# A four-layer network on one core: the delta stage in six families of array-tile products, closing and first norm as one stage

## The chip, the cores and the metric

The kernel runs on one core of a Trainium2 chip. The metric is the device time of one execution in microseconds (us), the median of several.

## What is computed

The input is x, two sequences (B = 2) of L = 2048 tokens with D = 128 channels, fp32. Four layers follow one another, each with a residual sum and a layer norm: a delta-rule attention, a top-1 mixture of experts, a linear attention, a top-2 mixture of experts. The change touches the first layer. It has H = 4 heads with keys of DK = 16 and values of DV = 32; q and k are normalised, beta is a sigmoid, and a state S is carried over the tokens:

```python
def step(S, xs):
    qc, kc, vc, bc = xs
    kb = kc * bc[:, None]
    A = jnp.tril(kb @ kc.T, -1)
    U = solve_triangular(eye + A, vc * bc[:, None] - kb @ S, lower=True)
    o = qc @ S + jnp.tril(qc @ kc.T) @ U
    return (S + kc.T @ U, o)
...
rms = o * jax.lax.rsqrt(jnp.mean(o * o, axis=-1, keepdims=True) + NORM_EPS)
out = rms * norm_w * (g * jax.nn.sigmoid(g))
return out.reshape(B, L, H * dvh) @ Wo
...
x = _layernorm(x + _L0_attn_ref(x, ...), axis=-1)
```

## The kernel before

The stages follow one another; within one, each engine has its own instruction list and waits on semaphores. Tokens are cut into 32 blocks of 128 (16 per sequence, PER), each block into NC = 4 chunks of CH = 32.

`stage_project` (L104) handles 8 groups of four blocks: convolution on VectorE (L356, L359), the projections on TensorE, the norms of q and k by a guess on VectorE (L369) and Newton steps on POOL (L95 to L101), the scaled kqn (L377), its transpose kqT, and the scores within a chunk. `stage_invert` (L411) inverts the triangular factors of half-chunks into tinv.

`stage_delta` (L510) goes through 16 steps t; a step handles block t of both sequences, so 8 pairs bh of sequence and head, and four chunks c. On TensorE a step has, in the order written in the loop over t:

- `first` (L584, 32 matmuls into psY), `across` (L602, 32 into psZ), `second` (L584, 32 into psY): they apply the inverse of a chunk, in two halves, to values and keys; ScalarE copies psY to y (L676) and psZ to zz (L678), VectorE subtracts to uw (L714).
- `per_chunk` (L624, L627, L630, 96 matmuls into psC): the products of keys, scores and uw that need no state. ScalarE copies the part that is added later to `on` (L683), VectorE makes the transfer matrix mt (L724) and the effective queries qe (L727).
- `scan(t - 1, c)`, c = 0 to 3, between the others: 8 matmuls mt x S into psS (L642), and 8 qe x S into psO (L650). VectorE adds psS and `on` to the next state S (L694), at the end of the step psO and `on` to the outputs oT (L698), which lie channel-major.

In a matmul the row place in the array follows from the partitions of the operands, the column place from those of the output: `row(c)` and `key(c)` begin at 32c, the output of L642 at `row(h)`:

```python
mm = nc.tensor.matmul(psS[row(h), b], mt[key(h), c, b], S[key(h), c, b], start=True, stop=True)
```

SP loads vk_now, gk_now and kq_now of the next step (L554 to L560), each behind the group that read the last one. POOL expands tinv into tb (L574).

`stage_close_delta` (L731), 8 groups: squares (ScalarE), head means by a matmul with ones_h (L819), Newton steps on POOL, the widened factors (L783) through TensorE (L828), gate and scaling, the output projection (L837), the residual sum (L869). `stage_norm` (L888) then makes the layer norm and the router's logits: statistics (L951), reciprocal (L974), two turns and the product with a router padded to 128 columns (L1063), and the copy of the logits.

Of the kernel before, what the change touches and what calls it, by code (L numbers as in the profile page):

```python
# [103 lines left out]
def stage_project(nc, io, sb):  # L104

    with ExitStack() as st:
# [9 lines left out]
        x, vk, kq, kqT, gk, gateT, mb, ident = (sb[n] for n in ("r", "vk", "kq", "kqT", "gk", "gateT", "mb", "ident"))  # L116
        mask_s, eye, ones_h = sb["mask_s"], sb["eye"], sb["ones_h"]
# [20 lines left out]
        b_step, a_step, a_done, k_copied = (sem(n) for n in ("b_step", "a_step", "a_done", "k_copied"))  # L138
# [8 lines left out]
        with nc.Block() as block:  # L147
# [16 lines left out]
            def _(pool):  # L164
# [13 lines left out]
                pool.memset(ones_h[:, :], 1.0 / DV).then_inc(const, 1)  # L178
# [3 lines left out]
                made = 7  # L182
# [5 lines left out]
                keep_where(ones_h[:, :], 0, [[-DV, H]], 1)  # L188
                keep_where(ones_h[:, :], DV - 1, [[DV, H]], -1)
# [33 lines left out]
            def _(pe):  # L223
# [9 lines left out]
                def project(g):  # L233
# [15 lines left out]
                    nc.tensor.matmul(psG[:, :], wall[:, QKW + H + D:WID], h[:, :], start=True, stop=True).then_inc(gate_ps, 1)  # L249
# [11 lines left out]
                def scores(g, pair):  # L261
# [5 lines left out]
                    for k in range(4):  # L267
                        n = blocks_of(g).start + k
                        for c in range(NC):
                            for i in range(2):  # L270
                                rows = slice((2 * pair + i) * CH, (2 * pair + i) * CH + DK)
                                mm = nc.tensor.matmul(psF[c * CH:(c + 1) * CH, i, k * 2 * CH:(k + 1) * 2 * CH],
                                                      kqT[rows, n, 0, c * CH:(c + 1) * CH], kqT[rows, n, :, c * CH:(c + 1) * CH],
                                                      start=True, stop=True)
                    mm.then_inc(f_ps, 1)

                pe.wait_ge(const, 14)
# [18 lines left out]
            def _(act):  # L296
# [5 lines left out]
                def copy_kq(g, half):  # L302
                    act.wait_ge(kq_ps, 2 * g + half + 1)
                    n = blocks_of(g).start + 2 * half
                    act.activation(kqT[:, n:n + 2], psE[:, :, :, :], ACT.Copy).then_inc(kq_sb, 1)
# [8 lines left out]
                for g in range(GROUPS + 2):  # L314
# [8 lines left out]
                    if g < GROUPS:  # L323
# [12 lines left out]
                        act.activation(gateT[:, span_of(g)], psG[:, :], ACT.Silu).then_inc(gate_done, 1)  # L336
                    if 1 <= g <= GROUPS:
                        act.wait_ge(normed, g)
                        act.activation(steps_of(kq, g - 1)[:, :, :, 0:DK], kqn[(g - 1) % 2][:, :, 0, :, 0:DK], ACT.Copy).then_inc(k_copied, 1)
# [9 lines left out]
            def _(dve):  # L349
# [30 lines left out]

                def mask_scores(g, pair):
                    dve.wait_ge(g_sb, 2 * g + pair + 1)
                    for i in range(2):
                        ins = nc.vector.tensor_tensor(steps_of(kq, g)[:, :, 2 * pair + i, DK:RW], psF[:, i, 0:4 * 2 * CH].rearrange("p (k a l) -> p k a l", k=4, a=2)[:, :, 1],
# [3 lines left out]
                dve.wait_ge(const, 14)  # L388
# [22 lines left out]
def stage_invert(nc, io, sb):  # L411

    SU = CH // SUB
    with ExitStack() as st:
# [6 lines left out]
        w_raw, of_head, tri2 = tmp("l_w_raw", [D, 4, D]), tmp("l_of_head", [P, NH]), tmp("l_tri2", [P, 2, LC])  # L421
        l_in, l_const, l_masks, l_ps = sem("l_in"), sem("l_const"), sem("l_masks"), sem("l_ps")
# [11 lines left out]
        with nc.Block() as block:  # L434
            @block.sync
            def _(sp):
# [6 lines left out]
                sp.dma_start(b_o[:, :], io["L1_wo_b"].rearrange("(a e) -> a e", a=1).broadcast_to([P, D])).then_inc(l_in, 16)  # L443
                sp.dma_start(sb["br"][:, :], io["L1_ffn_br"].rearrange("(a e) -> a e", a=1).broadcast_to([P, E])).then_inc(l_in, 16)
# [6 lines left out]
                sp.wait_ge(l_in, 16 * 9)  # L451
# [16 lines left out]
            def _(pe):  # L468
                pe.wait_ge(l_in, 16 * 9)
# [14 lines left out]
            def _(dve):  # L484
# [20 lines left out]
                dve.wait_ge(l_in, 16 * 9)  # L505
# [4 lines left out]
def stage_delta(nc, io, sb):  # L510

    with ExitStack() as st:
# [3 lines left out]
        def sem(name):  # L516
            return take(nc, name)

        def bank(name, shp):
            return st.enter_context(nc.psum_tensor(name, shp, F32))  # L520

        vk, kq, kqT, gk, mb, tinv, oT = (sb[n] for n in ("vk", "kq", "kqT", "gk", "mb", "tinv", "oT"))
        mask_s, eye = sb["mask_s"], sb["eye"]
        vk_now, kq_now, gk_now = tmp("vk_now", [P, B * H, RW]), tmp("kq_now", [P, B * H, RW]), tmp("gk_now", [P, B * H, CH])
        tb = [tmp(f"tb{i}", [P, B, H, 2, SUB]) for i in range(2)]
        y0, zz, uw = (tmp(n, [P, B * H * RW + CH]) for n in ("y0", "zz", "uw"))
        on = [tmp(f"on{i}", [P, NC, B, 2 * CH]) for i in range(2)]
        mt, qe = tmp("mt", [P, NC, B, CH]), tmp("qe", [P, B, NC, CH])
        S = tmp("S", [P, NC, B, DV])
        psY, psZ = bank("d_psY", [P, B * H, RW]), bank("d_psZ", [P, B * H, RW])  # L530
        psC, psS, psO = bank("d_psC", [P, NC, 512]), bank("d_psS", [P, B, DV]), bank("d_psO", [P, B, P])

        vk_in, kq_in, gk_in, y_ps, y_sb, z_ps, z_sb, w_ps, uw_done, c_ps, on_done, mt_done, qe_done, s_ps, s_sb, o_ps, o_done, const = (
            sem(n) for n in ("vk_in", "kq_in", "gk_in", "y_ps", "y_sb", "z_ps", "z_sb", "w_ps", "uw_done", "c_ps", "on_done",
                             "mt_done", "qe_done", "s_ps", "s_sb", "o_ps", "o_done", "d_const"))
        passed = sem("passed")
        expanded = [sem(f"expanded{i}") for i in range(2)]

# [1721 lines left out]
```

## Time and profile before

| | |
|---|---|
| median of 3 runs | 889.57 us (888.0 to 890.11) |
| profiled execution | 893.2 us, its span 890.2 us |
| mean granted TensorE clock | 0.807 of full speed |
| TensorE, VectorE, ScalarE, POOL busy | 634.6, 440.7, 324.0, 330.0 us |

A busy share is an average over stages with different limits, so the time has to be read by stage. Each fp32 matmul stands as two records in the trace, on PE (the matmul) and on PEld (its weight load). Busy time of overlapping records is counted once; groups begin before the one ahead has ended, so the distance between the starts tells what a group costs. PEclk is the granted clock, 0.50 for 1.2 GHz and 1.00 for 2.4 GHz.

### The profile page before, as it was taken

To read this page: it belongs to the slowest core of one execution; us is meant where nothing else is said; L and a number is where in the kernel's file an instruction comes from. 1 tells how busy PE (TensorE), PEld (TensorE's weight loads), DVE (VectorE), ACT (ScalarE), POOL (GpSimd) and SP (SyncE) were. 2 spreads that over 40 slices of the span, in tenths; PEclk is the share of its full clock that TensorE was granted. 3 is DMA by queue.
4 is the path that set the end of the run, shared out by engine and by line. 5 is a ranking of instruction groups with operands and counts; after the bars stand their busy time and mean duration, and the time that the engine had idled before them with its cause. 6 is when DMAs were issued, how large, how long until landed. Compare 5 with 4: busy or idle time off the path is not lost. (4 is left out here: it accounts for less than half of the span.)

```text
span 890.2 us, 38131 instructions
## 1 busy us (share of the span) xinstructions
PE 634.6 (71%) x15760; PEld 477.9 (54%) x15760; DVE 440.7 (50%) x1380; ACT 324.0 (36%) x743; POOL 330.0 (37%) x605
## 2 busy tenths in 40 slices
PE   5777105788888575439778069999942799999991
PEld 4565005787777564339778037676631355555550
DVE  3664440222222136746554225666538467676763
ACT  4555101112111122326455044546220455656561
POOL 3577202111120570334774673300002334545542
PEclk9888555567877586859999669999865799999996
DMA  3000231111110740264454210100006333333420
GB/s 103 8 15 21 78 94 65 44 53 65 55 70 33 217 141 1 42 150 135 134 159 132 57 46 19 28 4 5 4 2 96 87 95 104 104 105 106 102 84 1
DMA packets 62382, 63.70 MB, mean 72 GB/s; under 512 B 12431, under 2 KB 51902, under 8 KB 62016
## 3 DMA queue, kind: packets, MB, share of 16 engines
q1 hardware_dynamic: 57056, 52.35, 19.5%
q0 software_dynamic: 5216, 9.87, 5.3%
q8 instruction: 71, 1.16, 0.6%
q14 instruction: 39, 0.32, 0.1%
HBM read 20.50 MB, written 11.93 MB: 36 GB/s over the span
## 5 line engine op out<-in xcount | busy, mean ns | idle before, releaser
L1964 PE MATMUL e_psH<-wac,e_xT 128*64 x184 | 90.5, 615 | 0.8 <-ACT e_xT L2024 0.5
L1966 PE MATMUL e_psH<-e_up_w,e_xT 128*64 128x512 f32 x184 | 90.5, 615 | 0.0
L1909 POOL DMA_INDIRECT e_row<-xe_dram,e_read_at x46 | 44.6, 969 | 68.9 <-DVE spare L2155 43.7
L574 POOL TENSOR_TENSOR tb<-tinv,mb 128x128 f32<-128x128 f32 x64 | 24.3, 401 | 116.6 <-PE d_psY L584 116.6
L1914 POOL DMA_INDIRECT out<-spare,e_write_at x46 | 46.5, 1011 | 46.9 <-ACT spare L2041 36.6
L1309 ACT ACTIVATE e_hT<-e_psH,e_b 128x128 f32<-128x128 f32 x156 | 44.5, 369 | 39.2 <-PE e_psH L1265 39.2
L1221 POOL DMA_INDIRECT e_row<-xe_dram,e_read_at x39 | 38.7, 993 | 42.0 <-DVE spare L1380 27.4
L1265 PE MATMUL e_psH<-e_xT,e_up_w 128*128 128x128 f32 x312 | 45.4, 293 | 12.1 <-issue 9.7
L2148 DVE TENSOR_TENSOR e_h<-e_pre,e_psH 128x512 f32<-128x512 f32 x46 | 31.6, 688 | 41.7 <-ACT e_pre L2030 41.7
L1985 PE MATMUL e_psY<-vb,e_hT 128*64 x368 | 50.0, 279 | 2.9 <-issue 2.9
L1988 PE MATMUL e_psY<-e_down_w,e_hT 128*64 128x128 f32 x368 | 50.0, 279 | 0.0
L1265 PEld LDWEIGHTS e_psH<-e_xT,e_up_w 128*128 128x128 f32 x312 | 41.1, 206 | 14.0 <-issue 11.2
L2030 ACT ACTIVATE e_pre<-e_psH 128x512 f32<-128x512 f32 x46 | 27.5, 597 | 57.3 <-PE e_psH L1966 56.5
L1273 PE MATMUL e_psY<-wb,e_hT 128*128 x312 | 43.4, 284 | 3.3 <-DVE e_y L1378 1.4
L1695 DVE TENSOR_TENSOR spare<-l_psA,l_tri 128x512 f32<-128x512 f32 x64 | 39.7, 681 | 11.2 <-PE l_psA L1523 11.2
L1985 PEld LDWEIGHTS e_psY<-vb,e_hT 128*64 128x64 f32 x368 | 38.9, 136 | 10.7 <-issue 10.7
L584 PE MATMUL d_psY<-vk_now,tb 32*32 32x48 f32 x1024 | 18.3, 233 | 36.7 <-DMA vk_now<-vk 29.8
L1273 PEld LDWEIGHTS e_psY<-wb,e_hT 128*128 128x128 f32 x312 | 39.5, 199 | 4.3 <-issue 4.2
L683 ACT ACTIVATE on<-d_psC 128x512 f32<-128x512 f32 x16 | 9.6, 597 | 88.2 <-PE d_psC L630 88.2
L2018 ACT ACTIVATE e_up_w<-wac 128x512 f32 x46 | 28.8, 626 | 30.5 <-DVE e_words L2142 23.8
L1964 PEld LDWEIGHTS e_psH<-wac,e_xT 128*64 128x64 f32 x184 | 21.7, 137 | 33.6 <-issue 28.9
L1975 PEld LDWEIGHTS e_psT<-ident,e_h 128*128 128x128 f32 x184 | 19.3, 141 | 36.7 <-issue 35.7
(365 smaller groups left out, 1798.1 us busy)
## 6 DMA issues: line engine op xcount, KB each, us to landing
e_down_w<-vb SPq DMA_DIRECT2D x92, 128.0 KB, 2.0
e_up_w<-wa SPq DMA_DIRECT2D x39, 256.0 KB, 2.9
xe_dram<-xe SPq DMA_DIRECT2D x2, 2080.0 KB, 15.0
vk_now<-vk SPq DMA_DIRECT2D x16, 192.0 KB
kq_now<-kq SPq DMA_DIRECT2D x16, 192.0 KB
outs_dram<-spare SPq DMA_DIRECT2D x39, 64.0 KB, 1.7
r<-in_L_attn_hidden_states SPq DMA_DIRECT2D x8, 256.0 KB, 3.2
gk_now<-gk SPq DMA_DIRECT2D x16, 128.0 KB, 2.0
```

The source lines that it names most:

```text
L1221: pool.indirect_dma_start(out=row[g % ROWS][:, :], out_offset=None, in_=x_dram, in_offset=bass.IndirectOffsetOnAxis(ap=read_at[:, g:g + 1] ...
L1265: mm = nc.tensor.matmul(psH[g % 3][:, f], up_w[g % WDEEP][:, f * P:(f + 1) * P], xT[g % 2][:, :], start=True, stop=True)
L1273: mm = nc.tensor.matmul(psY[g % 2][:, 0:D], hT[g % DEEP][:, f], wb[:, bass.ds(who * NF + f, 1)].rearrange("p a d -> p (a d)"), start=(f == ...
L1309: act.activation(hT[g % DEEP][:, f], psH[g % 3][:, f], ACT.Gelu, bias=b1[:, bass.ds(who * NF + f, 1)]).then_inc(h_done, 1)
L1695: v.tensor_tensor(A[pair][:, r].rearrange("p k j l -> p (k j) l"), psA[r][:, :, :].rearrange("p k (j l) -> p (k j) l", l=C), tri[:, :].uns ...
L1909: pool.indirect_dma_start(out=row[g % ROWS][:, :], out_offset=None, in_=x_dram, in_offset=bass.IndirectOffsetOnAxis(ap=read_at[:, g:g + 1] ...
L1914: pool.indirect_dma_start(out=out, out_offset=bass.IndirectOffsetOnAxis(ap=write_at[:, g:g + 1], axis=0), in_=z[:, g], in_offset=None, bou ...
L1964: nc.tensor.matmul(psH[g % 2][0:HALF, j], xT[g % 2][:, 0:HALF], wac[:, bass.ds(who[0][j], 1)].rearrange("p a f -> p (a f)"), start=True, s ...
L1966: mm = nc.tensor.matmul(psH[g % 2][HALF:P, j], xT[g % 2][:, HALF:P], up_w[g % 2][j][:, :], start=True, stop=True)
L1985: nc.tensor.matmul(psY[0:HALF, j], hT[g % 2][:, j, k * P:k * P + HALF], wb[:, bass.ds(who[0][j] * NF + k, 1)].rearrange("p a d -> p (a d)" ...
L1988: mm = nc.tensor.matmul(psY[HALF:P, j], hT[g % 2][:, j, k * P + HALF:(k + 1) * P], down_w[g % DEEP][:, j, k], start=(k == 0), stop=(k == N ...
L2148: v.tensor_tensor(h[g % 2][:, :, :], pre[g % 2][:, :, :], psH[g % 2][:, :, F:2 * F], ALU.mult).then_inc(h_done, 1)
```

## The change

In the delta stage the three kinds of per-chunk products become two families of 32 matmuls: `against_w` makes, for scores and keys together (RW = 48 columns of kq_now), the products with w into psF; `with_u` makes those with u into psK, with kq_now as 48-column weights. There the 32 output rows and the 16 state rows of a chunk lie one below the other, in one half (64 columns) of the array and one of two banks of psK. `scan` then adds its 8 matmuls, mq (queries and transfer, 48 columns) against S, into the same region: the sum in PSUM is the output and the next state. VectorE copies the 16 state rows to S, ScalarE the 32 output rows, token-major, to o. Two buffers hold kq_now, mq and psK. The loop holds two steps in one pass.

The queries that mq needs are turned in `stage_project`, by four transposes on VectorE in each group. The gate is made token-major, by four matmuls of 128 columns for one of 512. The loads of Wo and the norm's weights, and their product wn, move into `stage_invert`; ones_h and its three operations at the start go. `stage_close` takes the place of `stage_close_delta` and `stage_norm`: head means by a VectorE reduction, roots by ScalarE, one turn, the output projection, residual, statistics by bn_stats and bn_aggr, the normalised tokens written straight to xe by ScalarE, a turn, and the route with 8 columns.

```diff
                     mm.then_inc(proj, 1)
                     if g:
                         pe.wait_ge(gate_done, g)
-                    nc.tensor.matmul(psG[:, :], wall[:, QKW + H + D:WID], h[:, :], start=True, stop=True).then_inc(gate_ps, 1)
+                    for k in range(4):
+                        mm = nc.tensor.matmul(psG[:, k * D:(k + 1) * D], h[:, k * P:(k + 1) * P], wall[:, QKW + H + D:WID], start=True, stop=True)
+                    mm.then_inc(gate_ps, 1)
...
+                def turn_queries(g):
+
+                    dve.wait_ge(normed, g + 1)
+                    for k in range(4):
+                        ins = nc.vector.transpose(qb[:, g, k * P:(k + 1) * P], kqn[g % 2][:, k, 1].rearrange("p h c -> p (h c)"))
+                    ins.then_inc(q_turned, 1)
+
...
                         convolve(g + 1)
+                    if 1 <= g <= GROUPS:
+                        turn_queries(g - 1)
                     if g < GROUPS:
                         normalise(g)
...
+                sp.dma_start(wo[:, :], io["L0_Wo"][:, :]).then_inc(l_in, 16)
+                for h in range(H):
+                    sp.dma_start(nw[h * DV:(h + 1) * DV, :], io["L0_norm_w"].rearrange("(n a) -> n a", a=1)).then_inc(l_in, 16)
...
+                nc.vector.tensor_scalar(sb["wn"][:, :], wo[:, :], nw[:, 0:1], None, ALU.mult)
...
-                    if t:
-                        sp.wait_ge(c_ps, t)
-                    sp.dma_start(kq_now[:, :, :].rearrange("p h c -> p (h c)"), kq[:, t].rearrange("p b h c -> p (b h c)")).then_inc(kq_in, 16)
-                sp.wait_ge(kq_in, 16 * PER)
+                    if t >= 2:
+                        sp.wait_ge(c_ps, t - 1)
...
-                    apply(1, lambda bh: zz[:, bh * RW:(bh + 1) * RW], psY, w_ps)
-
-                def per_chunk(t, start):
-
-                    pe.wait_ge(kq_in, 16 * t + 16)
+                    apply(1, lambda bh: zz[:, bh * RW:(bh + 1) * RW], psW, w_ps)
+
+                def against_w(t, i, loads, start=False):
+                    pe.wait_ge(kq_in[i], loads)
                     if not start:
-                        pe.wait_ge(on_done, t)
-                        pe.wait_ge(mt_done, t)
-                        pe.wait_ge(qe_done, t)
+                        pe.wait_ge(mq_done, t)
                     pe.wait_ge(uw_done, t + 1)
                     pe.sem_inc(passed, 1)
-                    for b in range(B):
-                        for h in range(H):
-                            bh, at = b * H + h, (b * H + h) * RW
-                            for c in range(NC):
-                                nc.tensor.matmul(psC[row(h), c, b * P:b * P + RW], uw[row(c), at + DV:at + DV + CH], kq_now[row(c), bh],
-                                                 start=True, stop=True)
-                            for c in range(NC):
-                                nc.tensor.matmul(psC[row(h), c, b * P + RW + CH:b * P + RW + 2 * CH], uw[row(c), at:at + DV], kq_now[row(c), bh, DK:RW],
-                                                 start=True, stop=True)
-                            for c in range(NC):
-                                mm = nc.tensor.matmul(psC[row(h), c, b * P + RW:b * P + RW + CH], kq_now[row(c), bh, 0:CH], uw[row(c), at:at + DV],
-                                                      start=True, stop=True)
+                    for bh in range(N8):
+                        for c in range(NC):
+                            mm = nc.tensor.matmul(psF[row(c), bh], uw[row(c), bh * RW + DV:bh * RW + DV + CH],
+                                                  kq_now[i][row(c), bh], start=True, stop=True)
+                    mm.then_inc(f_ps, 1)
+
+                def with_u(t, i, start=False):
+
+                    if not start:
+                        pe.wait_ge(o_done, t)
+                        pe.sem_inc(passed, 1)
+                    for bh in range(N8):
+                        for c in range(NC):
+                            mm = nc.tensor.matmul(psK[i][side(c), c % 2, bh * DV:(bh + 1) * DV], kq_now[i][row(c), bh],
+                                                  uw[row(c), bh * RW:bh * RW + DV], start=(bh == 0), stop=False, skip_group_check=True)
                     mm.then_inc(c_ps, 1)
 
-                def scan(t, c):
+                def scan(t, c, i):
 
                     pe.wait_ge(s_sb, NC * t + c + 1)
                     if c == 0:
-                        pe.wait_ge(mt_done, t + 1)
+                        pe.wait_ge(mq_done, t + 1)
                     pe.sem_inc(passed, 1)
-                    for b in range(B):
-                        for h in range(H):
-                            mm = nc.tensor.matmul(psS[row(h), b], mt[key(h), c, b], S[key(h), c, b], start=True, stop=True)
+                    for bh in range(N8):
+                        mm = nc.tensor.matmul(psK[i][side(c), c % 2, bh * DV:(bh + 1) * DV], mq[i][key(c), bh],
+                                              S[key(c), bh * DV:(bh + 1) * DV], start=False, stop=True, skip_group_check=True)
                     mm.then_inc(s_ps, 1)
-                    if c == 0:
-                        pe.wait_ge(qe_done, t + 1)
-                        pe.wait_ge(o_done, t + 1)
-                        pe.sem_inc(passed, 1)
-                    for b in range(B):
-                        for h in range(H):
-                            mm = nc.tensor.matmul(psO[row(h), b, row(c)], S[key(h), c, b], qe[key(h), b, c], start=True, stop=True)
-                    mm.then_inc(o_ps, 1)
-
-                pe.wait_ge(const, 3)
+
+                def step(t, i, loads):
+                    first(t + 1)
+                    scan(t - 1, 0, 1 - i)
+                    against_w(t, i, loads)
+                    scan(t - 1, 1, 1 - i)
+                    across(t + 1)
+                    scan(t - 1, 2, 1 - i)
+                    with_u(t, i)
+                    scan(t - 1, 3, 1 - i)
+                    second(t + 1)
+
+                pe.wait_ge(const, 1)
                 first(0, True)
-                across(0)
-                second(0)
-                per_chunk(0, True)
-                with pe.Fori(1, PER) as t:
-                    first(t, False)
-                    scan(t - 1, 0)
-                    across(t)
-                    scan(t - 1, 1)
-                    second(t)
-                    scan(t - 1, 2)
-                    scan(t - 1, 3)
-                    per_chunk(t, False)
+                across(0, True)
+                second(0, True)
+                first(1)
+                pe.wait_ge(const, 2)
+                against_w(0, 0, 16, True)
+                across(1)
+                with_u(0, 0, True)
+                second(1)
+                with pe.Fori(0, PER // 2 - 1) as m:
+                    step(2 * m + 1, 1, 16 * m + 16)
+                    step(2 * m + 2, 0, 16 * m + 32)
...
+                def output(t, c):
+                    act.wait_ge(s_ps, NC * t + c + 1)
+                    ins = act.activation(o[row(c), t:t + PER + 1:PER], finished(t, c), ACT.Copy)
+                    if c == NC - 1:
+                        ins.then_inc(o_done, 1)
+
...
                 def state(t, c):
+                    to = (c + 1) % NC
-                    nc.vector.tensor_tensor(S[:, (c + 1) % NC], psS[:, :, :], on[t % 2][:, c, :, 0:CH], ALU.add).then_inc(s_sb, 1)
...
+                    v.tensor_copy(S[key(to), :], psK[t % 2][64 * (c // 2) + CH:64 * (c // 2) + RW, c % 2, 0:N8 * DV]).then_inc(s_sb, 1)
...
+                def transfer(t):
+                    dve.wait_ge(f_ps, t + 1)
+                    v.tensor_tensor(mq[t % 2][:, :, CH:RW], eye[:, 0:DK].unsqueeze(1).broadcast_to([P, N8, DK]), psF[:, :, CH:RW], ALU.subtract)
+                    q = queries[:, t // 4, :, t % 4].rearrange("p b (h l) -> p b h l", h=H)
+                    v.tensor_tensor(mq[t % 2][:, :, 0:CH].rearrange("p (b h) l -> p b h l", b=B), q,
+                                    psF[:, :, 0:CH].rearrange("p (b h) l -> p b h l", b=B), ALU.subtract).then_inc(mq_done, 1)
+
...
+                for g in range(G + 2):
+                    if g < G:
+                        turn(g)
+                    if g == 2:
+                        pe.wait_ge(router_in, 32)
+                    if g >= 2:
+                        turn_normed(g - 2)
+                    if g < G:
+                        output(g)
+                    if g >= 2:
+                        route(g - 2)
...
+                    if 0 <= g < G:
                         scale(g)
-                    if g:
+                    if g + 1 < G:
...
+                        statistics(g - 1)
+                    if g + 1 < G:
+                        invert_head_root(g + 1)
+                    if 1 <= g <= G:
+                        invert_root(g - 1)
+                    if g >= 2:
+                        copy_logits(g - 2)
```

On TensorE in the loop of the delta stage before, from the first scan on (x8, x32 are matmuls in a row; the rows of per_chunk alternate from here on):

```order
L642 MATMUL d_psS<-S,mt 32x32 x8
L650 MATMUL d_psO<-qe,S 32x32 x8
L584 MATMUL d_psY<-zz,tb 32x48 x32
L636 REGISTER_ALU
L642 MATMUL d_psS<-S,mt 32x32 x8
L650 MATMUL d_psO<-qe,S 32x32 x8
L636 REGISTER_ALU
L642 MATMUL d_psS<-S,mt 32x32 x8
L650 MATMUL d_psO<-qe,S 32x32 x8
L624 MATMUL d_psC<-kq_now,uw 32x48 x4
L627 MATMUL d_psC<-kq_now,uw 32x32 x4
L630 MATMUL d_psC<-uw,kq_now 32x32 x4
```

The same place in the change, from the first scan of a step to the last group of it:

```order
L667 MATMUL d_psK<-S,mq 48x32 x8
L638 ISA
L645 MATMUL d_psF<-kq_now,uw 32x48 x32
L662 REGISTER_ALU
L667 MATMUL d_psK<-S,mq 48x32 x8
L626 MATMUL d_psZ<-y,gk_now 32x48 x32
L662 REGISTER_ALU
L667 MATMUL d_psK<-S,mq 48x32 x8
L656 MATMUL d_psK<-uw,kq_now 48x32 x32
L662 REGISTER_ALU
L667 MATMUL d_psK<-S,mq 48x32 x8
L606 MATMUL d_psW<-zz,tb 32x48 x32
```

A scan is 8 matmuls for 16, a group of 32 stands between every two scans, and the run of per_chunk is gone.

On VectorE in the loop of the projection before:

```order
L377 TENSOR_TENSOR kqn<-kqr,rn 128x32x16
L356 TENSOR_SCALAR conv<-xT,cw 128x512
L359 SCALAR_TENSOR_TENSOR conv<-xT,cw,conv 128x512 x3
L365 TENSOR_REDUCE n<-sq 128x32
L367 TENSOR_SCALAR n<-n 128x32
L369 TENSOR_SCALAR rn<-n 128x32
```

And in the change:

```order
L375 TENSOR_TENSOR kqn<-kqr,rn 128x32x16
L354 TENSOR_SCALAR conv<-xT,cw 128x512
L357 SCALAR_TENSOR_TENSOR conv<-xT,cw,conv 128x512 x3
L383 STREAM_TRANSPOSE qb<-kqn 128x128 x4
L363 TENSOR_REDUCE n<-sq 128x32
L365 TENSOR_SCALAR n<-n 128x32
L367 TENSOR_SCALAR rn<-n 128x32
```

The transposes stand between the convolution of the next group and the guess rn, which POOL waits for.

## Rows read from the trace of the kernel before

**Rows 1.** The page, its first line.

```profile
span 890.2 us, 38131 instructions
```

**Rows 2.** Stretches: us; PE, PEld, DVE, ACT, POOL busy (records); PEclk; DMA share; GB/s.

```profile
0.00:107.00 107.00, 63.96 (x1268) 50.15 (x1268) 52.25 (x109) 46.62 (x100) 59.66 (x171) 0.81 0.18 47
133.70:291.90 158.20, 121.91 (x8192) 114.26 (x8192) 38.16 (x128) 26.68 (x48) 25.03 (x67) 0.68 0.15 54
291.90:341.00 49.10, 32.22 (x192) 31.21 (x192) 14.43 (x33) 9.30 (x16) 30.60 (x106) 0.69 0.53 162
341.00:369.80 28.80, 16.37 (x96) 14.37 (x96) 21.20 (x136) 11.41 (x25) 0.00 (x0) 0.76 0.00 1
```

**Rows 3.** Timeline of ScalarE, the copy that ends a step: start, us, operation.

```profile
147.51 0.60 ACT L683 ACTIVATE on<-d_psC 128x512 f32<-128x512 f32 x1 [7.28 <-PE d_psC L630]
162.62 0.60 ACT L683 ACTIVATE on<-d_psC 128x512 f32<-128x512 f32 x1 [9.67 <-PE d_psC L630]
172.93 0.60 ACT L683 ACTIVATE on<-d_psC 128x512 f32<-128x512 f32 x1 [5.61 <-PE d_psC L630]
...
235.66 0.60 ACT L683 ACTIVATE on<-d_psC 128x512 f32<-128x512 f32 x1 [5.61 <-PE d_psC L630]
243.61 0.60 ACT L683 ACTIVATE on<-d_psC 128x512 f32<-128x512 f32 x1 [4.27 <-PE d_psC L630]
...
286.91 0.60 ACT L683 ACTIVATE on<-d_psC 128x512 f32<-128x512 f32 x1 [5.62 <-PE d_psC L630]
```

**Rows 4.** Timeline of TensorE in a step at clock 0.50.

```profile
165.18 1.50 PE L602 MATMUL d_psZ<-y,gk_now 16*32 16x48 f32 x64 [0.22 <-issue]
166.44 0.46 PE L642 MATMUL d_psS<-S,mt 16*32 16x32 f32 x16
166.66 0.44 PE L650 MATMUL d_psO<-qe,S 16*32 16x32 f32 x16
```

**Rows 5.** Timeline of TensorE in a step at clock 1.00.

```profile
244.09 0.88 PE L584 MATMUL d_psY<-vk_now,tb 32*32 32x48 f32 x64 [0.53 <-issue]
244.88 0.33 PE L642 MATMUL d_psS<-S,mt 16*32 16x32 f32 x16
```

**Rows 6.** Stretches of TensorE: us, PE busy (records), PEclk, DMA share, GB/s.

```profile
170.00:173.00 3.00, 2.89 (x224) 0.50 0.01 3
...
236.00:239.00 3.00, 2.67 (x192) 0.91 0.36 131
248.00:251.00 3.00, 2.54 (x175) 0.50 0.04 13
```

**Rows 7.** Timeline, weight loads of the head means at clock 0.50.

```profile
295.94 3.49 PEld L819 LDWEIGHTS c_psM<-ones_h,c_sq 128*128 128x128 f32 x16 [4.89 <-DVE c_wn L872]
```

**Rows 8.** Timeline of TensorE in the linear attention, where the array tile changes.

```profile
529.37 1.64 PE L1534 MATMUL l_psR<-l_vw,l_kt 64*32 64x32 f32 x64
...
561.83 0.43 PE L1545 MATMUL l_psO<-l_qT,l_S 32*32 32x64 f32 x16
562.18 0.86 PE L1553 MATMUL l_psO<-spare,l_vw 64*32 64x64 f32 x64
```

**Rows 9.** Groups of VectorE by form: count, busy us, mean ns, idle before.

```profile
L727 DVE TENSOR_TENSOR qe<-kqT,d_psC 128x256 f32<-128x256 f32 x16 | 6.6, 414 | 0.0
L869 DVE TENSOR_TENSOR r<-r,c_psO 128x512 f32<-128x512 f32 x8 | 5.5, 689 | 4.6 <-PE c_psO L837 4.6
L951 DVE BATCH_NORM_STATS2 n_stats<-r 128x6 f32<-128x128 f32 x16 | 3.3, 277 | 1.5 <-PEq L47 1.5
L974 DVE RECIPROCAL n_rstd<-n_sd 128x4 f32<-128x4 f32 x8 | 1.0, 168 | 0.1
L872 DVE TENSOR_SCALAR c_wn<-c_wo,c_nw 128x128 f32<-128x128 f32 x1 | 0.3, 286 | 3.9 <-DMA c_nw<-in_L_attn_norm_w 3.9
```

**Rows 10.** Timeline of VectorE in the projection's loop, one group apart.

```profile
56.23 0.71 DVE L377 TENSOR_TENSOR kqn<-kqr,rn 128x512 f32<-128x512 f32 x1 [1.50 <-POOL rn L101]
...
65.60 0.71 DVE L377 TENSOR_TENSOR kqn<-kqr,rn 128x512 f32<-128x512 f32 x1 [1.36 <-POOL rn L101]
```

More of the change, by code:

```diff
@@ L525, in stage_delta @@
+        kq_now = [tmp(f"kq_now{i}", [P, N8, RW]) for i in range(2)]
         tb = [tmp(f"tb{i}", [P, B, H, 2, SUB]) for i in range(2)]
[L526 to L536, printed above, removed]
+        y0, zz, uw = (tmp(n, [P, N8 * RW + CH]) for n in ("y0", "zz", "uw"))
+        mq = [tmp(f"mq{i}", [P, N8, RW]) for i in range(2)]
@@ L667, in _, with solved @@
+                scan(t - 1, 0, 0)
+                against_w(t, 1, 16 * PER // 2)
+                scan(t - 1, 1, 0)
+                with_u(t, 1)
+                scan(t - 1, 2, 0)
+                scan(t - 1, 3, 0)
                 for c in range(NC):
-                    scan(PER - 1, c)
+                    scan(t, c, 1)
             @block.scalar
             def _(act):
-                for t in range(PER):
+                def solved(t):
                     act.wait_ge(y_ps, t + 1)
@@ new lines, in sem, with banks @@
+            return take(nc, f"c_{name}")
+        def banks(name):
+            return [st.enter_context(nc.psum_tensor(f"c_{name}{i}", [P, 4, P], F32)) for i in range(2)]
+        o, gate, r, ident, wn, xe, logits = (sb[n] for n in ("o", "gate", "r", "ident", "wn", "xe", "logits"))
+        sq, og, oo, xs = ([tmp(f"{n}{i}", [P, 4, D]) for i in range(2)] for n in ("sq", "og", "oo", "xs"))
+        oT = [tmp(f"oT{i}", [P, 4, D]) for i in range(2)]
+        ms, sdo, rs = (tmp(n, [P, BLOCKS, H]) for n in ("ms", "sdo", "rs"))
@@ new lines, in route @@
+                def route(g):
+                    pe.wait_ge(x_sb, g + 1)
+                    if g >= 2:
+                        pe.wait_ge(l_sb, g - 1)
+                    for k in range(4):
+                        mm = nc.tensor.matmul(psL[g % 2][:, k, 0:E], xs[g % 2][:, k], router[0][:, :], start=True, stop=True)
+                    mm.then_inc(l_ps, 1)
+                for g in range(G + 2):
[7 more added lines that the diff above has]
+                        output(g)
+                    if g >= 2:
+                        route(g - 2)
@@ new lines, in statistics @@
+                def statistics(g):
+                    s = blocks_of(g)
+                    dve.wait_ge(r_done, g + 1)
+                    for n in range(s.start, s.stop):
+                        ins = nv.bn_stats(stats[:, n], r[:, n])
+                    ins.then_inc(stat, 1)
+                    dve.wait_ge(stat, 2 * g + 1)
+                    for n in range(s.start, s.stop):
+                        ins = nv.bn_aggr(mv[:, n], stats[:, n])
+                    ins.then_inc(stat, 1)
+                    dve.wait_ge(stat, 2 * g + 2)
+                    nv.tensor_scalar(ve[:, s], mv[:, s, 1], EPS, None, ALU.add).then_inc(var, 1)
```

493 lines of the change are left out of this document (177 added, 316 removed).

## Prediction

> **What bounds the kernel now.** I read the span first, then the stretches by stage, then inside the delta stage the steps on ScalarE's timeline, TensorE's groups, and its clock. The profiled execution took 893.2 us, 3.0 more than its span [rows 1]; it lies 3.6 above the median of the runs, 889.57, and the sum below is made against it and shifted by 3.6 at the end.
>
> The stretches [rows 2] show where to look: projection, delta, closing, norm. The delta stage is the largest with 158.2 us; TensorE is busy for 121.91 of them, VectorE for 38.16, ScalarE for 26.68, DMA at a share of 0.15. TensorE in its program order is the bound, and its mean clock is only 0.68. The copy of psC that ends each of the 16 steps [rows 3] gives the step: 10.3 us from 162.62 and again from 172.93, 7.95 from 235.66, and 139.4/15 = 9.3 from the first copy to the last. The first full step took 15.1 (147.51 to 162.62), which I read as first passes through the code.
>
> What a group costs at 1.2 GHz stands in [rows 4]: 64 records of 32x48 (each fp32 matmul leaves two records) hold the next group back by 166.44 − 165.18 = 1.26 us, and a scan's 16 state records, spread over four tiles, hold the 16 output records back by 0.22. At 2.4 GHz the 64 records take 0.79 [rows 5]. The clock windows [rows 6] show that a busy TensorE does not by itself get 2.4 GHz here: 170 to 173 has 2.89 us busy of 3.00 at 0.50, the scans and families of 32x48. The clock reaches 0.91 in 236 to 239, behind the run of per-chunk matmuls that ends each step, 192 records without a wait, and is back at 0.50 in 248 to 251.
>
> **The delta stage, part by part.** The change removes the 192-record run, half the scan's records (8 output matmuls a scan; outputs are now 32 of the 48 weight columns) and the ScalarE copy, the adds and the output evictions around them. It adds two 64-record families, against_w and with_u. A step goes from 512 to 384 records: five groups and four scans of 16. Three things stand against the smaller count.
>
> First, a scan's 16 records now all sit in one tile: rows 32c, columns of the half c // 2. Before, each of four tiles had 4 records of the 16. No row has a 48-column weight load in one tile. The nearest is the head mean of the closing stage [rows 7]: 16 records at 0.50 that load 128 columns and stream 4 take 3.49 us, 0.218 a record, 1.70 ns a column. For 48 columns that is 0.081 a record, 1.3 us a scan. The low bound is the scan of now, four records of 32 columns in a tile in 0.22 [rows 4], 0.055 each: 0.88 a scan. The high bound is load (0.081) and stream of 32 columns (0.053 at the same ns a column) one after the other: 2.1. I take 1.3, since the column price of rows 7 also gives 0.054 for the 32 columns of rows 4: the load sets the pace, and the stream hides behind it.
>
> Second, families are 32x32 array tiles and scan and with_u are 32x64 ones, so the shape changes six times a step, where before it never did. By [rows 8], 64 records that alternate between 64x32 and 128x32 take 1.64; at the 0.79 of rows 5 they would need 0.8, so 0.85/15 = 0.06 a change. In the attend pair the second group starts 0.35 behind 16 records which need 16 x 0.79/64 = 0.20: 0.15. I take 0.13 each, 0.8 a step; the ends are 0.35 and 0.9.
>
> Third, the loop head. It now comes once in two steps; TensorE's gaps of 0.22 to 0.53 ahead of a group [rows 4, 5] are the price of a wait and a jump, and I take 0.27 a step.
>
> A step at 1.2 GHz is then 5 x 1.27 + 4 x 1.3 + 0.8 + 0.27 = 12.6 us; at 2.4 it would be 5 x 0.79 + 4 x 0.68 + 0.4 + 0.27 = 7.4. VectorE's state copy between two scans (at most 0.41 for 128x256 [rows 9], for 16 rows of as many elements) and its semaphores lie beside the group between two scans, 1.27 long, and cost nothing; without that cover, in the last five scans, each shows about 0.8. The loads of vk, gk and kq have a whole step of lead in SP's order, as before, at a DMA share of 0.15 [rows 2].
>
> The clock decides between 12.6 and 7.4. After the change no stretch of a step is longer than two groups (second, then first) before a scan of one tile and 16 rows. The only stretch of the stage that was seen to raise the clock, the per-chunk run, is gone, and all that stood in the windows at 0.50 stays. I take 1.2 GHz for the whole stage.
>
> The stage: the prologue has eight groups for four and a run worth three, so it ends 13.8 + 2.5 behind the start; 2 more for first passes; 14 steps of 12.6 make 176; the epilogue has two groups, eight scans, the five uncovered state copies and three shape changes, 2.5 + 10.3 + 4 + 0.4 = 17. In all 212, against 158: **+54**.
>
> **Projection: +5.5.** Four 128x128 transposes on VectorE stand in each group between the convolution and the norm's guess, for which POOL's Newton steps and the next kqn wait: one chain of 9.37 us a group (56.23 to 65.60 [rows 10]). A transpose is bounded by a quarter of the 128x512 product, 0.18 [rows 10], and by the 128x128 scaling, 0.29 [rows 9]; four are 0.7 to 1.2, I take 0.9. Times seven groups 6.3, less 0.8 for three short POOL operations at the start that nobody waits for any more. The gate's four matmuls in place of one add weight loads on TensorE, which is busy for 63.96 of 107 us, and the five loads moved into the inversion sit in a queue well ahead of their use: nothing for both; without their cover some 3.5 and 2.4.
>
> **Closing and norm: −14.** Two stages of 77.9 us become one. A group's VectorE work is three 128x512 operations (3 x 0.69 [rows 9]), four statistics at 0.28, four aggregates and six small ones at 0.17: 4.9. The copy of the logits two groups back waits for the route, that for ScalarE's copy (0.60, as the copies of rows 3), that for the root of the statistics just made; the route's 8 records with 128-column weights take half of rows 7, 1.75. With 0.2 for the root and 0.3 for semaphores the period is 7.2; it may be 6.4 at a higher clock, 8.2 with slower handoffs. Six full periods, 43, and 21 for filling and draining: 64, so −14, between −22 and −6. The weights of the next layer are issued at its start as before.
>
> **Sum.** 893.2 + 54 + 5.5 − 14 = 938.7; less 3.6, **935 us** for the median.
>
> **Rivals.** *The clock rises to 2.4 GHz and stays.* For it: five groups without a VectorE chain between them. Against it: 170 to 173 at 0.50 with 2.89 us busy. The step is 7.4; 14 x 5.2 = 73 less, and 8 less in prologue and epilogue: 854, faster, on the other side of my forecast. It decides from a mean step of 9.35, where the stage's loss (14 x 3.25 = 45.5) equals projection and closing. The Trainium skill, "TensorE: Matmul & The Clock Gate", section "Why this matters for your kernels", has a rule for this case: keep TensorE busy without longer pauses and it runs at the full clock. By that rule this rival is the outcome; the trace disagrees in the window just named. Chance 0.14.
>
> *The clock goes up and down as now.* The step is near 9.3 again: 14 x 3.3 + 5 = 51 less, 884, at the point of no change. For it: second and first stand together, 128 records, two thirds of the run that raised it. Chance 0.12.
>
> *The scan's loads are cheap*, at 0.055 a record: 0.42 less in each of 64 scans, 27 less, 908. Against it stands the column price of rows 7. Chance 0.15.
>
> *Load and stream do not overlap in one tile*: 0.8 more a scan, 989. In rows 4 four records of one tile would then take 4 x 0.107 = 0.43, not 0.22. The Trainium skill, same page, section "The mechanism", says that a weight load overlaps a running matmul only when the row group differs, which would make this the outcome; the 0.22 of the same row group disagrees. Chance 0.04.
>
> *The forecast*, 1.2 GHz and 1.3 a scan: 0.55.
>
> **How the numbers follow.** The forecast's own range is 918 to 960: down by a cheaper change of shape (6) and more from closing (8), up by no gain from closing (14), first passes of a longer unrolled code (5) and 0.1 a scan for semaphores (6). With the two middle rivals the range is 882 to 960; the clock at full and the serial loads, together 0.18, stay out. A measurement here can tell about 0.3% (2.7 us) from no change. Faster: the full clock, 0.14, and most of the alternating one, 0.09, together 0.23. Same: 0.02. Slower: the rest, 0.75.
>
> **What would show it.** Right: the delta stage near 212 us with a granted clock of 0.50 throughout; a period of 12.6 between the copies to y; a scan's 16 records over 1.3 us in one tile while 64-record groups keep 1.27; closing as one stage of 64; the projection's loop at 10.3. Wrong: a granted clock near 1.00 in the delta stage, steps under 9.35, or 16-record scans of under 0.9 at 0.50.

## The result, and the profile after

The change is slower. Its median is 924.85 us over 10 runs (913.99 to 931.99), beside 891.65 for the kernel before on the same chip; the ratio is 1.035 with a 95% interval of 1.031 to 1.039. Ratios, here and below, leave out runs that are more than 1.5% above the fastest of the same kernel; medians leave out none. The forecast was 935 beside 889.57, a ratio of 1.051: the direction and the place were right, the loss was forecast too large by a third. The profiled execution took 926.12 us, 32.9 more than that of before.

The stretches by stage, with the columns of [rows 2], show where it went:

```profile
0.00:108.00 108.00, 63.77 (x1312) 55.10 (x1312) 54.80 (x134) 46.62 (x99) 59.20 (x168) 0.80 0.17 47
139.40:341.10 201.70, 188.84 (x6144) 178.77 (x6144) 45.79 (x112) 41.11 (x96) 23.68 (x63) 0.54 0.12 43
341.10:400.40 59.30, 41.34 (x192) 35.98 (x192) 37.63 (x137) 29.95 (x74) 10.12 (x9) 0.59 0.44 134
```

The delta stage starts at 139.4, 5.7 later than in [rows 2], and takes 201.7 for 158.2, +43.5, with 6144 records for 8192: a quarter fewer records, and TensorE is busy for 188.84 us for 121.91. Its mean granted clock fell from 0.68 to 0.54. Closing and first norm take 59.3 for 77.9, −18.6. What follows takes 524.0 for 520.4; these 3.6 lie in three stages whose code is the same in both kernels, and no cause was found for them. Together 5.7 + 43.5 − 18.6 + 3.6 = 34.2, the difference of the two spans.

TensorE's timeline in one step at 1.2 GHz (start, us, operation, as in [rows 4]):

```profile
203.93 1.50 PE L606 MATMUL d_psY<-vk_now,tb 32*32 32x48 f32 x64 [0.20 <-issue]
205.36 1.48 PE L667 MATMUL d_psK<-S,mq 16*48 16x32 f32 x16
206.77 1.50 PE L645 MATMUL d_psF<-kq_now,uw 32*32 32x48 f32 x64
...
214.89 1.50 PE L606 MATMUL d_psW<-zz,tb 32*32 32x48 f32 x64
216.20 1.50 PE L606 MATMUL d_psY<-vk_now,tb 32*32 32x48 f32 x64
217.63 1.48 PE L667 MATMUL d_psK<-S,mq 16*48 16x32 f32 x16
```

The distances between starts answer to the terms of the sum. A scan of 16 records holds the next group back by 206.77 − 205.36 = 1.41 us. A group of 64 holds a scan back by 217.63 − 216.20 = 1.43, where the array shape changes behind it, and the next group of the same shape by 216.20 − 214.89 = 1.31, where it does not: about 0.12 for the change. A scan is thus 1.29 and 0.12; it has a quarter of a group's records and costs about as much.

The copies of psY to y on ScalarE give the steps:

```profile
195.33 0.49 ACT L711 ACTIVATE y<-d_psY 128x384 f32<-128x384 f32 x1 [2.38 <-PE d_psY L606]
205.49 0.49 ACT L711 ACTIVATE y<-d_psY 128x384 f32<-128x384 f32 x1 [2.78 <-PE d_psY L606]
217.76 0.49 ACT L711 ACTIVATE y<-d_psY 128x384 f32<-128x384 f32 x1 [2.38 <-PE d_psY L606]
230.43 0.49 ACT L711 ACTIVATE y<-d_psY 128x384 f32<-128x384 f32 x1 [2.78 <-PE d_psY L606]
```

The steps are 12.3 and 12.7 us, but the first of these is 10.16. The stretches of TensorE (columns of [rows 6]) show the clock ahead of that short step, at its start and in the rest of it:

```profile
183.00:195.00 12.00, 12.00 (x384) 0.50 0.12 44
195.30:198.70 3.40, 3.40 (x162) 0.96 0.16 58
198.70:205.50 6.80, 6.59 (x226) 0.52 0.14 48
```

TensorE is busy for all of 183 to 195 at 0.50. Behind it the clock rises for a few us and falls again, in the same step. Four of the fourteen steps of the loop have such a rise.

In the projection's loop on VectorE, kqn to kqn is now 10.15 us, with the four transposes at 0.88 together:

```profile
58.79 0.71 DVE L375 TENSOR_TENSOR kqn<-kqr,rn 128x512 f32<-128x512 f32 x1 [1.36 <-POOL rn L101]
63.16 0.88 DVE L383 STREAM_TRANSPOSE qb<-kqn 128x128 f32<-128x128 f32 x4
68.94 0.71 DVE L375 TENSOR_TENSOR kqn<-kqr,rn 128x512 f32<-128x512 f32 x1 [1.57 <-POOL rn L101]
```

### The profile page after: what moved, and what is told of

Its sections match the earlier page's. It is cut to its first block and busy times, and to the rows that moved or that the text cites. A ratio compares the mean times of both kernels' runs of the same rounds, so it can differ in the third digit from the quotient of the medians.

```text
span 924.4 us, 33751 instructions
## 1 busy us (share of the span) xinstructions
PE 701.2 (76%) x13664; PEld 542.8 (59%) x13664; DVE 456.8 (49%) x1364; ACT 348.5 (38%) x823; POOL 309.1 (33%) x503
## 3 DMA queue, kind: packets, MB, share of 16 engines
q8 instruction: 75, 1.23, 0.6%
## 5 line engine op out<-in xcount | busy, mean ns | idle before, releaser
L667 PE MATMUL d_psK<-S,mq 16*48 16x32 f32 x1024 | 89.7, 256 | 3.0 <-DVE S L744 3.0
L744 DVE COPY S<-d_psK 16x256 f32<-16x256 f32 x64 | 27.0, 422 | 125.4 <-PE d_psK L667 125.4
L667 PEld LDWEIGHTS d_psK<-S,mq 16*48 16x48 f32 x1024 | 82.4, 179 | 8.4 <-issue 3.6
L719 ACT ACTIVATE spare<-d_psK 32x256 f32<-32x256 f32 x64 | 24.0, 374 | 96.3 <-PE d_psK L667 96.3
L606 PE MATMUL d_psY<-vk_now,tb 32*32 32x48 f32 x1024 | 24.3, 276 | 31.5 <-DMA vk_now<-vk 28.7
L1899 PEld LDWEIGHTS e_psY<-vb,e_hT 128*64 128x64 f32 x368 | 39.7, 138 | 10.5 <-issue 10.5
```

The lines of the kernel that those rows point to most:

```text
L667: mm = nc.tensor.matmul(psK[i][side(c), c % 2, bh * DV:(bh + 1) * DV], mq[i][key(c), bh], S[key(c), bh * DV:(bh + 1) * DV], start=False, s ...
L1899: nc.tensor.matmul(psY[0:HALF, j], hT[g % 2][:, j, k * P:k * P + HALF], wb[:, bass.ds(who[0][j] * NF + k, 1)].rearrange("p a d -> p (a d)" ...
```

## The experiments

My theory behind the prediction had three parts: the scan in one array tile pays for its weight loads one after the other; the clock stays at 1.2 GHz; the transposes lengthen the projection's loop. The rivals were a cheap load, a clock that answers to a denser step, and a loop that is long for another reason. Each kernel was timed in turns with the kernel before on the same chip, so ratios are compared; the medians of the kernel before were 888 to 894 us in these comparisons. Code cuts are shortened: several lines may stand on one, and `...` marks what is left out.

**Fewer columns in a scan's weights.**

```diff
-    psK[i][side(c), c % 2, ...], mq[i][key(c), bh],
+    psK[i][slice(64 * (c // 2), 64 * (c // 2) + 40), c % 2, ...], mq[i][key(c), bh, 0:40],
```

> The changed kernel, but each scan matmul loads 40 of its 48 weight columns; the last 8 rows of the state are left out of the scan's products. Theory: the load of the one tile sets a scan's time (1.70 ns a column at the granted clock 0.50), so 16 records take 16 x 0.068 = 1.09 us for 1.30, 0.2 less in each of 64 scans: the kernel is 13 us faster than the change, near 911. Rival (the 32-column stream or a fixed cost per record sets it): no change, 925; a scan still 1.3 us at 0.50.

908.86 us, a ratio of 1.0245 (1.0206 to 1.0284) where the change has 1.035: some 9 us faster, 13 expected. The timeline of TensorE at 0.50:

```profile
205.47 1.27 PE L667 MATMUL d_psK<-S,mq 16*40 16x32 f32 x16
206.67 1.50 PE L645 MATMUL d_psF<-kq_now,uw 32*32 32x48 f32 x64
```

A scan with its change of shape takes 1.20 for 1.41. The streams and the records are the same; only the columns to load are fewer, and 8 columns in 16 records give 0.21 us, 1.64 ns a column, beside 1.70 from [rows 7]. The load sets the pace, not the stream and not a fixed cost.

**The scan in two tiles, and back in one.** In `two_sides` psK has one bank for each chunk, and the column half follows from the sequence. It then takes all the columns that its two buffers had, so there is one buffer only, with_u goes behind first, and uw gets a second buffer.

```diff
-    psK[i][side(c), c % 2, bh * DV:(bh + 1) * DV]
+    psK[side(b), c, h * DV:(h + 1) * DV]
...
+    first(t + 1); with_u(t - 1, 1 - i); scan(t - 1, 0, 1 - i)
+    across(t + 1); scan(t - 1, 1, 1 - i)
+    against_w(t, i, loads); scan(t - 1, 2, 1 - i)
+    second(t + 1); scan(t - 1, 3, 1 - i)
```

> The changed kernel, but the 8 matmuls of a scan lie in two array tiles, one column half per sequence, and the step's order is first, with_u, scan, across, scan, against_w, scan, second, scan. Theory (the load in one tile is serial): 8 records in each tile take 0.65 us in place of 1.30; a step loses 4 x 0.65, gains two changes of array shape at 0.13: 12.3 becomes about 10.0; 14 steps and eight late scans make it about 37 us faster than the change, near 888. Rival (a fixed cost per record, or state copies in two pieces come late): step stays over 12, 925 or more.

890.41 us, a ratio of 1.0049 (1.0018 to 1.008); nearly all of the change's loss is gone. Order and tile had changed together, so `one_side` takes the tile back in the new order, in the scan and in with_u alike: `psK[side(c // 2), c, bh * DV:(bh + 1) * DV]`.

> two_sides in the same order and with the same copies, but all 8 matmuls of a scan in one array tile again, the column half given by the chunk. Theory (the gain of two_sides is the tile): a scan goes from 0.65 back to 1.30, the step from 9.6 to 12.2, 64 scans: 40 us slower than two_sides, near 930 where the kernel before takes 890. Rival (the order and the place of with_u made the gain): 890.

934.78 us, a ratio of 1.0511 (1.0437 to 1.0585): 0.046 of 890, 41 us, lie between the two. The timelines of TensorE at 0.50, first two_sides, then one_side:

```profile
201.11 1.02 PE L656 MATMUL d_psK<-uw,kq_now 32*48 32x32 f32 x64
201.88 0.85 PE L669 MATMUL d_psK<-S,mq 16*48 16x32 f32 x16
...
204.09 0.85 PE L669 MATMUL d_psK<-S,mq 16*48 16x32 f32 x16
204.87 1.50 PE L644 MATMUL d_psF<-kq_now,uw 32*32 32x48 f32 x64
```

```profile
209.20 1.50 PE L656 MATMUL d_psK<-uw,kq_now 32*48 32x32 f32 x64
210.50 1.46 PE L669 MATMUL d_psK<-S,mq 16*48 16x32 f32 x16
...
213.33 1.48 PE L669 MATMUL d_psK<-S,mq 16*48 16x32 f32 x16
214.74 1.50 PE L644 MATMUL d_psF<-kq_now,uw 32*32 32x48 f32 x64
```

The same 16 records hold the next group back by 0.78 in two tiles and by 1.41 in one: half the load time, 0.65, and the same change of shape. The expectation left out that with_u changes tiles too: its 64 records lie in eight tiles in two_sides and in four in one_side, and they hold the scan behind them back by 0.77 and 1.30. Steady steps are 9.6 to 9.7 us in two_sides and 12.67 in one_side; of the 3.0 between them four scans make 2.5 and with_u 0.5, both by the tile. The order gains nothing: one_side is slower than the change itself.

**The transposes behind the guess.**

```diff
-    turn_queries(g - 1); normalise(g)
+    normalise(g); turn_queries(g - 1)
```

> The changed kernel, but the transposes of the queries stand behind the norm's guess on VectorE, not ahead of it. Theory (they lengthen the loop since POOL waits for the guess): the loop's period goes from 10.2 back to 9.4, 5 to 6 us faster than the change, near 919. Rival (the loop is long for another reason, the gate's four matmuls on TensorE, or the transposes delay the masks as much): no change, 925.

914.08 us, a ratio of 1.031 (1.0276 to 1.0344), which does not stand apart from the change's 1.035. The trace does tell: the loop is back at 9.39, on VectorE:

```profile
55.82 0.71 DVE L375 TENSOR_TENSOR kqn<-kqr,rn 128x512 f32<-128x512 f32 x1 [0.50 <-POOL rn L101]
65.21 0.71 DVE L375 TENSOR_TENSOR kqn<-kqr,rn 128x512 f32<-128x512 f32 x1 [0.31 <-POOL rn L101]
```

and the first copy to y in the delta stage comes 3.4 us earlier (138.59 for 141.94). The order in VectorE's list made the loop longer, not the transposes as such.

> The kernel two_sides with the transposes behind the norm's guess as in turn_late. Theory (the two effects lie in different stages and add): 890.4 less about 4, 886, level with the kernel before. Rival (the time is taken back where the stages meet): 890.

Both together: 887.63 us, a ratio of 0.9961 (0.9932 to 0.999), so less than 1% faster than the kernel before, and 0.9 points below two_sides. The first copy to y comes 6.0 us earlier than in two_sides (136.98 for 143.00). Nothing is taken back where the stages meet; how far the two gains add up exactly can't be said, since turn_late alone moved the ratio by only 0.4 points.

**Work that only fills.** Five experiments add products whose result nobody uses, to see whether the clock is what binds. In `dense1` they are short and stand ahead of four groups.

```diff
+    nc.tensor.matmul(full[n][:, N8 * RW:512], sb["ident"][:, :], sb["ident"][:, :], start=True, stop=True)
```

> The changed kernel plus one product of 128 rows, 128 weight columns and 128 streamed columns, its result unused, ahead of each group first, across, second and against_w: four a step. Theory (the stage lies just below what lifts the clock, as the brief rises in steps of 10.2 us show): the granted clock is near 1.00 for most of the stage, a step is about 7.4 + 4 x 0.4 = 9, and the kernel becomes faster by adding work: about 40 us faster than the change, 885. Rival (the clock does not answer to this): four times 0.43 of load and stream and 0.13 for a change of shape more a step: 12.3 becomes 14.5, about 955.

986.09 us, a ratio of 1.1154 (1.1098 to 1.1211): the rival, and more than it said. In 231.0 to 246.3 TensorE is busy for all of 15.30 us at 0.50. Over 155 to 380 the mean is 0.56, beside 0.54 in the loop of the change: four short products a step, whose load is as long as their stream, do not lift the clock for long. They also brought a cost of another kind, at the head of the loop on TensorE's timeline:

```profile
226.51 0.77 PE L613 MATMUL d_psY<-ident 128*128 128x128 f32 x2 [4.51 <-issue]
...
229.56 1.41 PE L607 MATMUL d_psY<-vk_now,tb 32*32 32x48 f32 x57 [1.98 <-issue]
```

These are 6.5 us in which TensorE waits for nothing that the profile shows. Such a head, of 5.8 to 6.5 us, stands in five of the seven passes of two steps, 30 us in all, about what the run lies above the rival's 955; and the page's instruction queue moved 121 packets for 75 in the change, 46 more. `after_dense`, below, shows the same once: its pass has 4 records more and not 16, one head in seven costs 6.9 us (5.09 and 1.83 of issue, from 294 to 302), and its queue moved 84 packets, 9 more. So some nine packets go with each such head; that the code of the longer loop is loaded again is the likely reading, but no run varied the length of the loop alone.

`two_late_dense` has one product a step with a long stream, ahead of with_u:

```diff
+    nc.tensor.matmul(psK[:, 0, H * DV:H * DV + 384], sb["ident"][:, :], qb[:, 0, 0:384], start=True, stop=True)
```

> The kernel two_late plus one product a step whose result is not used, ahead of with_u: 128 rows, one weight load, 384 streamed columns, so that second, first, this and with_u stand close together. Theory (the delta stage is bound by its granted clock, and what was missing in dense1 is long streams, not records): the clock goes to 1.00 and mostly stays, a step goes from 9.6 to about 6.8 with 0.64 of the new product in it, 14 x 2.8 = 39 and the ends: near 845. Rival (the clock does not answer, as in dense1): two records of 384 columns at 1.7 ns are 1.3 us a step more: near 907.

863.49 us, a ratio of 0.9656 (0.9598 to 0.9714): 3.4% faster than the kernel before, by more work on the engine that binds, in five of six runs. The sixth took 889.65 and is not in the ratio. The stretches of its TensorE:

```profile
162.00:176.00 14.00, 12.01 (x450) 0.62 0.12 42
176.00:184.00 8.00, 7.87 (x398) 0.83 0.19 66
184.20:255.70 71.50, 68.39 (x3861) 1.00 0.21 74
```

From 184.2 the clock is at 1.00 without a break, and ten steps take 71.5 us, 7.15 each with the product in them. Of the 18 us that are missing to the expected 845, 14 x 0.35 = 5 are in the steps; the start, at 0.62 up to 176, has most of the rest.

With 256 streamed columns for 384:

> two_late_dense with 256 streamed columns for 384. Theory (the clock has room): it stays at 1.00 in the delta stage behind the first passes; a step loses 0.2 us, 3 us in all, 860. Rival (384 was needed): steps fall back to 9.6 and more, 880 to 895.

Mostly the rival. Five of six runs took 888 to 895 us and one 864.85, so no single number stands for it; the profiled run, one of the five, shows both levels:

```profile
184.00:211.00 27.00, 27.00 (x988) 0.50 0.12 44
211.00:219.00 8.00, 7.54 (x398) 0.83 0.19 67
219.00:233.00 14.00, 13.40 (x803) 1.00 0.21 76
233.00:241.00 8.00, 8.00 (x404) 0.79 0.19 67
241.00:263.00 22.00, 21.98 (x785) 0.50 0.13 48
```

The same steps run at 0.50 for 27 us, with TensorE busy throughout, at 1.00 for 14, and at 0.50 again. The margin is thin in either kernel. With 384 columns five of six runs came near 864 us, with 256 one of six; the two kernels ran on different chips, so that the columns make this difference is likely and not shown.

Does the long stream do it alone? `after_dense` puts one of 256 columns ahead of with_u in the changed kernel as it is:

> The changed kernel, its scans in one tile and its order as they are, plus one product a step whose result is not used, ahead of with_u: 128 rows, 256 streamed columns. Theory (the long stream alone lifts the clock): at 1.00 a step is 7.4 + 0.43 + 0.26 for two changes of shape = 8.1 for 12.0, some 50 us faster than the change, near 872. Rival (two_late_dense stays up because its scans are half as long and second, first and with_u stand together; here the one-tile scans let the clock fall): mostly 0.50, 0.85 + 0.26 more a step, 15 us slower than the change, 940.

961.98 us, a ratio of 1.0757 (1.0671 to 1.0844). In 187 to 268 the clock is 0.52; steps are 13.7 and 14.2 us, but for one of 11.6. So 256 columns do not lift the clock here. This does not show that the scans' tile is the reason: with 256 columns two_late_dense256 mostly stayed down too, and the changed kernel was not run with 384.

And the kernel before, with 256 columns ahead of its per-chunk run:

> The kernel before plus one product a step whose result is not used, ahead of the per-chunk run: 128 rows, 256 streamed columns. Theory (the kernel before loses by the falls of its clock): the run raises the clock in more steps, the step goes from 9.3 towards 8.4 (7.95 and 0.43 for the product), up to 14 us faster than before. Rival (falls come from the scans' stretches, which stay as they are): 16 x 0.43 to 0.85 = 7 to 14 us slower.

904.84 us, a ratio of 1.0146 (1.0103 to 1.019): the rival. Its steps come at 9.65 on average (144.8 us for 15), beside 9.3 without the product.

## Why the prediction was right, and where it was off

**The projection**, +5.5: 5.7, by the mechanism named, a loop of 10.15 for 9.37; turn_late took the loop back, though its delta stage began only 3.4 us earlier.

**The price of a scan**, 1.3 us: 1.29 and the change of shape. Of the three bounds the column price was the right one; scan40 and one_side against two_sides show that it is the load in the tile. So the cheap load is excluded as a rival. So is load and stream one after the other, 2.1: the measured 1.29 has no room for the stream. The Trainium skill ("TensorE: Matmul & The Clock Gate", section "The mechanism") says in its list of what overlaps that a weight load overlaps a running matmul only when the row group differs, though the section opens with a second case, a load into the background weight buffer. By the list alone the scan would take 2.1; the trace disagrees with that, since all 16 records of L667 have the same row group and take 0.081 each, the load alone.

The same price fits first, across, second and against_w. `row(c)` or `key(c)` gives the rows and `row(c)` the columns of their products, so they lie in four tiles, 16 records in each; they load 32 columns and stream 48, and 16 x 48 x 1.70 ns is 1.31, as measured. Here the stream is the longer of the two. That the longer one sets the pace in a tile is worked out from these groups and the scans at 0.50; no run changed the streamed columns alone.

**The change of shape**, 0.13: 0.12 on this timeline. **The ends**: the prologue takes 16.3 us up to the first group of the loop at 155.68, as forecast; the epilogue 17.7 for 17, its uncovered scans 2.06 apart, where 1.3 and 0.8 make 2.1:

```profile
330.74 1.45 PE L667 MATMUL d_psK<-S,mq 16*48 16x32 f32 x16 [0.61 <-DVE S L744]
332.80 1.45 PE L667 MATMUL d_psK<-S,mq 16*48 16x32 f32 x16 [0.61 <-DVE S L744]
```

**The clock**: this is the step that failed in size. "I take 1.2 GHz for the whole stage" gave 14 x 12.6 + 2 = 178 us for the steps; they took 323.3 − 155.7 = 167.6. Steps wholly at 0.50 are 12.3 and 12.7, so the price was right. But in four of the fourteen the clock rises for a few us, as at 195.3, right behind second and first, and such a step is 10.16 where the rise is whole. All four are among the seven steps in which first follows second inside a pass of the loop; the seven that begin at the loop's head, with 0.2 us or more of issue ahead of first as at 203.93, have none. Fourteen steps of 12.5 would be 175, so the rises gave back at least 7 of the 10 us that the forecast had too much; the rest lies in the price, 12.6 for 12.5, and in the 2 us for first passes. The reason given for 0.50, no stretch longer than two groups, was not strict enough: these two do raise the clock now and then, and it does not hold. To that extent the low clock was forecast by a reason that holds only in part. The rival of an alternating clock was thus partly true, at a mean step of 12.0 and not 9.3. Among the changed kernels the full clock held over whole steps only in those that have both the shorter scans and the added stream; whether it needs both, and why three of the seven steps inside a pass stay at 0.50, is open.

**Closing**, −14: −18.6. The terms named for the period, 4.9, 0.6, 1.75, 0.2 and 0.3, add up to 7.75 and not to the 7.2 that was used, so by its own terms this part should have said about −10, and it was off by more than the number tells. The logits' copy waits for the route, as said, but the period is shorter. VectorE's timeline:

```profile
358.17 0.19 DVE L967 COPY logits<-c_psL 128x32 f32<-128x32 f32 x1 [1.23 <-PE c_psL L853]
358.27 0.69 DVE L937 TENSOR_TENSOR c_oo<-c_og,c_rs 128x512 f32<-128x512 f32 x1
...
364.33 0.19 DVE L967 COPY logits<-c_psL 128x32 f32<-128x32 f32 x1 [1.23 <-PE c_psL L853]
364.44 0.69 DVE L937 TENSOR_TENSOR c_oo<-c_og,c_rs 128x512 f32<-128x512 f32 x1
```

This period is 6.2 us; the five between the copies from 358.17 to 390.19 are 6.4 on average, for 7.2. The wait for the route is 1.23 here, and 2.7 at most in those five, not the nearly 3 us that I had put in a row behind the statistics: the route's 8 records take 1.06 here, at a granted clock of 0.72, and not the 1.75 of 0.50, and VectorE's reciprocals and the shift run beside the chain.

Against the profiled execution the forecast, 938.7, lay 12.6 us too high: 10.5 in the delta stage and 4.6 in closing, less 0.2 in the projection and 3.6 in the stages behind, which it had put at nothing; the last 1.3 is the difference of time and span, 3.0 before and 1.7 now. The misses cancelled only in small part, and the slower time comes from the terms that were named: scans, groups and changes of shape cost what was said, at a clock that stayed low in ten of fourteen steps.

## What to carry to other kernels

Count small fp32 products by the array tile they load, not by their number: a quarter fewer records cost 43 us in the delta stage, most of it because a scan's weights all went to one tile, where loads queue at 0.081 us each for 48 columns at half clock. With two tiles the time from the stage's first product to the first turn of closing fell from 204.6 to 174.5 us, 30 of the 43; the other 13 stand beside a granted clock of 0.50 for 0.68. Spread the products of a dependent step over column halves first, and only then save evictions. And where a stage runs at half clock with its TensorE busy all the time, try one long stream whose result is not used beside the densest groups: here it gave back 24 us in five of six runs, a fourth filler changed nothing in five of six, and three others only cost time.

## What the hardware showed that was not expected

A busy TensorE does not by itself raise its clock here: 12.00 of 12.00 us busy at 0.50 in the change, 106.04 of 106.04 in two_sides (from 181.96 to 288), 27.00 of 27.00 with 256 columns, and there 1.00 for the same steps a little later. The Trainium skill ("TensorE: Matmul & The Clock Gate", section "Why this matters for your kernels") asks only that TensorE be kept busy without longer pauses; by that rule all of these should have run at 2.4 GHz, and the trace disagrees. Two kernels that differ only in the columns of one product, 384 and 256, ran the steps at 1.00 and mostly at 0.50 in their profiled runs; each had a run of the other kind among its six. And with sixteen more records in each pass of the loop, some 6 us appeared at its head in five of seven passes, as issue and not as anybody's busy time.
